# Down products of a mixture-of-experts tail from rounded operands, high and low parts side by side

### Which function is being tuned?

```python
def _forward(x3, ...):
    idx, w = _route(x, router_w, router_b, corr_bias)
    c = (jax.nn.one_hot(idx, E, dtype=w.dtype) * w[..., None]).sum(1)
    h = jax.nn.silu(jnp.einsum('th,ehi->tei', x, gWg) + gbg) * (jnp.einsum('th,ehi->tei', x, gWu) + gbu)
    out_e = jnp.einsum('tei,eih->teh', h, gWd) + gbd      # down product, H = 192
    moe_out = jnp.einsum('te,teh->th', c, out_e)
    hs = jax.nn.silu(x @ sWg + sbg) * (x @ sWu + sbu)
    shared = hs @ sWd + sbd
    return (moe_out + shared).reshape(orig_shape)
...
h = h + _L0_ffn_ref(_layernorm(h, axis=-1), ...)
```

### Which lines change?

For blocks 0 to 10 (`SPLIT_MB` = 11) both operands of the down product are split. ScalarE rounds `hid` to `hid_hi` and VectorE forms `hid_lo`; the down weights are split in three parts into `down_sides`, whose columns 0 to 191 are the high part and 192 to 383 the remainder. Each tile then takes one matmul of `hid_hi` with all 384 columns and one of `hid_lo` with the high 192, both float32r. Every tile has a PSUM bank of its own (3 to 7), so from step 13 gates and ups share banks 0 to 2 in rotation, and an up product waits for the gated values of the unit before it. At step 26 VectorE adds the low side (columns 192 to 383) to the tokens, in three instructions, before the last three blocks go on in float32 in columns 0 to 191. Buffers for the routing weights and the transposed scores move into tiles that are free by then.

```diff
+SPLIT_MB = MB - 3
+DOWN_PARTS = [(0, 4), (4, 8), (8, SPLIT_MB)]
+def gate_bank(u):
+    return u % 2 if u < ROUTE_AT else (1, 2, 0)[(u - ROUTE_AT) % 3]
+def up_bank(u):
+    return 2 + u % 2 if u < ROUTE_AT else (0, 1, 2)[(u - ROUTE_AT) % 3]
...
             def up(u):
...
+                if u >= ROUTE_AT:
+                    pe.wait_ge(s_gated, u)
+                elif u >= 2:
+                    up_taken(u - 2)
...
+                if m < SPLIT_MB:
+                    pe.wait_ge(s_down_lo, 1 + [m < b for _, b in DOWN_PARTS].index(True))
+                if m == SPLIT_MB:
+                    pe.wait_ge(s_summed, (NT + 1) // 2)
                 for t in tiles:
                     a, n = TILES[t]
-                    last = pe.matmul(gather(t), hid[0:r, m % BLOCK_SLOTS, a:a + n], down_raw[0:r, m, :],
-                                     start=(m == 0 and t % 2 == 0), stop=(m == MB - 1), skip_group_check=True)
+                    o, k = ps[0:n, 3 + t, 0:2 * D], m % BLOCK_SLOTS
+                    if m < SPLIT_MB:
+                        pe.matmul(o, hid_hi[0:r, k, a:a + n], down_sides[0:r, m, :],
+                                  start=(m == 0), stop=(m == SPLIT_MB - 1), skip_group_check=True)
+                        last = pe.matmul(o[:, 0:D], hid_lo[0:r, k, a:a + n], down_sides[0:r, m, 0:D],
+                                         start=False, stop=False, skip_group_check=True)
+                    else:
+                        last = pe.matmul(o[:, 0:D], hid[0:r, k, a:a + n], down_raw[0:r, m, :],
+                                         start=False, stop=(m == MB - 1), skip_group_check=True)
...
+            def high_hid(w):                                   # ScalarE, one step after the weighing
+                m, j = UNITS[WEIGHED[w]]
+                a, n = PARTS[j]
+                act.wait_ge(s_hid, w - N_SHARED_UNITS + 1)
+                act.activation(hid_hi[:, m % BLOCK_SLOTS, a:a + n], hid[:, m % BLOCK_SLOTS, a:a + n],
+                               ACT.Copy).then_inc(s_hid_hi, 1)
...
+            def low_hid(w):                                    # VectorE, the same step
+                m, j = UNITS[WEIGHED[w]]
+                a, n = PARTS[j]
+                dve.wait_ge(s_hid_hi, SHARED_MB + w - N_SHARED_UNITS + 1)
+                k = m % BLOCK_SLOTS
+                dve.tensor_tensor(hid_lo[:, k, a:a + n], hid[:, k, a:a + n], hid_hi[:, k, a:a + n].bitcast(f32),
+                                  ALU.subtract).then_inc(s_hid_lo, 1)
...
+            def add_low_side(t):
+                tiles, n = min(2, NT - t), TILES[t][1]
+                dve.wait_ge(s_block_down, SPLIT_MB)
+                dve.tensor_tensor(h2_tok[0:n, t:t + tiles, :], ps[0:n, 3 + t:3 + t + tiles, D:2 * D],
+                                  h2_tok[0:n, t:t + tiles, :], ALU.add).then_inc(s_summed, 1)
...
+                if step == SUM_AT:
+                    add_low_side(0)
                 if 2 <= step < NU:
                     gated(step)
+                if step == SUM_AT:
+                    add_low_side(2)
...
                 if 1 <= step < NU and step not in BY_POOL:
                     times_up(step)
+                if step == SUM_AT:
+                    add_low_side(4)
```

More of the change, by code:

```diff
@@ L119 @@
 LATE_W = NU - 2
+SUM_AT = max(step for step, downs in DOWN_AT.items() for m, _ in downs if m == SPLIT_MB - 1) + 1
+SPLIT_W = FIRST_OF[SPLIT_MB]
 def experts_of(m):
@@ L185, in tower @@
         attn = sb("attn", [128, 2, T])
-        scoresT = sb("scoresT", [EXPERTS, T])
+        scoresT = h_tok[0:EXPERTS, :, :].rearrange("p t d -> p (t d)")[:, 0:T]
         scores = sb("scores", [128, NT, EXPERTS])
@@ L205, in tower @@
         c_slots += [w[:, i, :].bitcast(f32) for w in (xw_hi, xw_lo) for i in range(2)]
-        c_own = sb("c_own", [128, ROUTED_MB - len(c_slots), T])
-        c_slots += [c_own[:, i, :] for i in range(ROUTED_MB - len(c_slots))]
+        c_slots += [attn[:, i, :] for i in range(2)]
+        c_slots += [kv_tok[:, :, :].rearrange("p s d -> p (s d)")[:, 0:T]]
         sig_g = sb("sig_g", [128, S_SLOTS, PART_MAX])
@@ L212, in tower, with gate_ps, up_ps @@
         hid = sb("hid", [128, BLOCK_SLOTS, T])
+        hid_hi = sb("hid_hi", [128, BLOCK_SLOTS, T], f32r)
+        hid_lo = sb("hid_lo", [128, BLOCK_SLOTS, T], f32r)
+        down_sides = sb("down_sides", [128, SPLIT_MB, 2 * D], f32r)
         c_rows = hid[C_ROW:C_COLS, BIAS_BLOCK, :]
+        def gate_ps(u):
+            return ps[0:rows_of(UNITS[u][0]), gate_bank(u), 0:PARTS[UNITS[u][1]][1]]
+        def up_ps(u):
+            return ps[0:rows_of(UNITS[u][0]), up_bank(u), 0:PARTS[UNITS[u][1]][1]]
         def made(u):
@@ L270, in tower @@
         s_hid_late = sem("s_hid_late")
+        s_down_hi, s_down_lo = sem("s_down_hi"), sem("s_down_lo")
+        s_hid_hi, s_hid_lo = sem("s_hid_hi"), sem("s_hid_lo")
+        s_summed = sem("s_summed")
         s_up_copied, s_prod_pool = sem("s_up_copied"), sem("s_prod_pool")
@@ L514, in turn_scores, with hidden @@
                 last.then_inc(s_scores_ps, 1)
-            def hidden(u, at, bank, done):
+            def hidden(u, at, o, done):
                 m, j = UNITS[u]
@@ L522, in hidden @@
                 hi, lo = moe_hi[:, m % MOE_SLOTS, :], moe_lo[:, m % MOE_SLOTS, :]
-                product(ps[0:r, bank + u % 2, 0:n],
+                product(o,
                         [hi[:, at:at + r], hi[:, at + r:at + 2 * r]], [lo[:, at:at + r], lo[:, at + r:at + 2 * r]],
@@ L536, in gate, with up_taken @@
                     pe.wait_ge(s_xT, 2 * NT)
-                if u >= 2:
+                if u > ROUTE_AT:
+                    up_taken(u - 2)
+                elif u >= 2:
                     pe.wait_ge(s_gated, u - 1)
-                hidden(u, 0, 0, s_gate)
-            def up(u):
[L542 to L548, removed]
+                hidden(u, 0, gate_ps(u), s_gate)
+            def up_taken(u):
+                if u in BY_POOL:
+                    pe.wait_ge(s_up_copied, BY_POOL.index(u) + 1)
+                else:
+                    pe.wait_ge(s_prod, by_vector(u))
+            def up(u):
+                if u >= ROUTE_AT:
+                    pe.wait_ge(s_gated, u)
+                elif u >= 2:
+                    up_taken(u - 2)
+                hidden(u, 2, up_ps(u), s_up)
             def turn_combine():
@@ L555, in turn_combine @@
                 last.then_inc(s_combine_ps, 1)
-            def gather(t):
-                return ps[0:TILES[t][1], 4 + t // 2, D * (t % 2):D * (t % 2 + 1)]
             def down(m, tiles):
@@ L565, in down @@
                 if m < SHARED_MB:
[L566 to L569, removed]
+                    pe.wait_ge(s_hid_lo, m + 1)
                     if m == 0:
-                        pe.wait_ge(s_down_in, 16)
-                    if m == BIAS_BLOCK:
                         pe.wait_ge(s_c_rows, 2)
-                        pe.wait_ge(s_down_b, 32)
+                elif m < SPLIT_MB:
+                    pe.wait_ge(s_hid_lo, SHARED_MB + upto - N_SHARED_UNITS + 1)
                 elif upto >= LATE_W:
@@ L727, in sigmoid @@
                     act.wait_ge(s_gated, u - S_SLOTS + 1)
-                act.activation(sig_g[0:r, u % S_SLOTS, 0:n], ps[0:r, u % 2, 0:n], ACT.Sigmoid,
+                act.activation(sig_g[0:r, u % S_SLOTS, 0:n], gate_ps(u), ACT.Sigmoid,
                                bias=col("gate_b")[0:r, m:m + 1]).then_inc(s_sig, 1)
@@ L735, in scores_of, with high_down, high_shared @@
                                bias=col("router_b")[0:EXPERTS, :]).then_inc(s_scoresT, 1)
+            def high_down(i):
+                a, b = DOWN_PARTS[i]
+                act.wait_ge(s_down_in, 16)
+                act.wait_ge(s_down_b, 32)
+                act.activation(down_sides[:, a:b, 0:D], down_raw[:, a:b, :], ACT.Copy).then_inc(s_down_hi, 1)
+            def high_shared(m):
+                r = C_COLS if m == BIAS_BLOCK else rows_of(m)
+                for u in (UNITS.index((m, 0)), UNITS.index((m, 1))):
+                    act.wait_ge(s_prod, by_vector(u))
+                    if u in BY_POOL:
+                        act.wait_ge(s_prod_pool, BY_POOL.index(u) + 1)
+                if m == BIAS_BLOCK:
+                    act.wait_ge(s_c_rows, 2)
+                act.activation(hid_hi[0:r, m, :], hid[0:r, m, :], ACT.Copy).then_inc(s_hid_hi, 1)
+            def high_hid(w):
[4 more added lines that the diff above has]
+                               ACT.Copy).then_inc(s_hid_hi, 1)
             def copy_up(u):
@@ L743, in copy_up @@
                     act.wait_ge(s_prod_pool, i - UP_SLOTS + 1)
-                act.activation(up_b[0:r, i % UP_SLOTS, 0:n], ps[0:r, 2 + u % 2, 0:n], ACT.Identity,
+                act.activation(up_b[0:r, i % UP_SLOTS, 0:n], up_ps(u), ACT.Identity,
                                bias=col("up_b")[0:r, m:m + 1]).then_inc(s_up_copied, 1)
@@ L782, in _ @@
             copy_kv(7)
+            high_down(0)
             take_attn(1, 0)
```

(48 more changed lines are left out.)

### What did one profiled run look like?

The page is one execution under the profiler, slowest core; times in us unless marked ns, Lnnn a source line. Parts: engine busy times, 40 slices in busy tenths (PEclk is TensorE's granted clock), DMA queues, the critical chain, the costliest instruction groups (busy, mean ns, idle before and its releaser), DMA issues.

```text
span 118.8 us, 2261 instructions
## 1 busy us (share of the span) xinstructions
PE 109.9 (92%) x758; PEld 100.8 (85%) x758; DVE 61.9 (52%) x194; ACT 45.3 (38%) x113; POOL 65.7 (55%) x106
## 2 busy tenths in 40 slices
PE   6969986998999999999998989999999999999990
PEld 2649965987899798888987979999999999999980
DVE  0046999527701496698469493527333333333821
ACT  4000654654475305455657558315313131111100
POOL 8101686509599434444444896399994949423000
PEclk9999999999999999999999999999999999999999
DMA  3999999300006650000006000377895000000005
GB/s 95 321 372 360 403 384 358 158 4 3 0 8 186 177 170 0 6 0 0 0 0 177 0 8 10 116 246 253 238 254 125 0 0 0 0 6 0 0 0 153
DMA packets 6940, 13.63 MB, mean 115 GB/s; under 512 B 1377, under 2 KB 3330, under 8 KB 6802
## 3 DMA queue, kind: packets, MB, share of 16 engines
q1 hardware_dynamic: 6930, 13.50, 35.4%
HBM read 13.01 MB, written 0.49 MB: 114 GB/s over the span
## 4 chain that ended last, share of the span: by engine, by line
PE 74%; DVE 9%; DMA 5%; issue 4%; POOL 2%; ACT 2%; SPq 2%; DVEq 0%; POOLq 0%; ACTq 0%
PE ps L374 34%; PE ps L581 19%; PE ps L399 7%; PE ps L479 5%; DMA patch_sb<-in_patches 5%; PE ps L461 4%; PE ps L415 2%; PE ps L496 2%; DVE h_tok L1039 1%; DVE stats L988 1%; DVE choice L1150 1%; ACT sig_g L728 1%; DVE marked L1178 1%; SPq L293 1%; SPq L298 1%
## 5 line engine op out<-in xcount | busy, mean ns | idle before, releaser
L374 PE MATMUL ps<-x1T,moe_hi 128*128 128x256 f32 (+3 forms) x168 | 40.8, 311 | 1.3 <-DVE wide L1116 0.9
L374 PE MATMUL ps<-x1T,moe_lo 128*128 128x256 f32 (+3 forms) x112 | 32.5, 298 | 0.0
L374 PEld LDWEIGHTS ps<-x1T,moe_hi 128*128 128x128 f32 (+1 forms) x168 | 28.2, 185 | 2.6 <-issue 1.9
L1116 DVE SCALAR_TENSOR_TENSOR wide<-ps,small_sb,sig_g 128x256 f32<-128x256 f32 (+3 forms) x28 | 14.5, 523 | 26.9 <-ACT sig_g L728 26.9
L728 ACT ACTIVATE sig_g<-ps,small_sb 128x256 f32<-128x256 f32 (+3 forms) x28 | 14.2, 506 | 30.6 <-PE ps L374 30.5
L581 PE MATMUL ps<-patch_sb,hid 128*128 128x192 f32 (+3 forms) x140 | 24.7, 326 | 0.0
L581 PEld LDWEIGHTS ps<-patch_sb,hid 128*128 128x128 f32 (+3 forms) x140 | 22.1, 182 | 0.2
L828 POOL TENSOR_TENSOR moe_lo<-moe_raw,moe_hi 128x512 fp32r<-128x512 f32 (+1 forms) x14 | 17.2, 1237 | 9.1 <-ACT moe_hi L695 9.0
L374 PEld LDWEIGHTS ps<-x1T,moe_lo 128*128 128x128 f32 (+1 forms) x112 | 20.7, 185 | 0.1
L841 POOL TENSOR_TENSOR root<-root,half_power 128x1 f32<-128x1 f32 (+1 forms) x10 | 5.5, 551 | 14.4 <-DVE root L1000 14.4
L399 PEld LDWEIGHTS ps<-patch_sb 128*128 128x128 f32 (+1 forms) x60 | 10.2, 194 | 2.8 <-DMA patch_sb<-in_patches 1.3
(11 more groups left out here) (101 smaller groups left out, 156.4 us busy)
## 6 DMA issues: line engine op xcount, KB each, us to landing
moe_raw<-in_moe_w SPq DMA_DIRECT2D x7, 512.0 KB, 3.8
patch_sb<-in_down_w SPq DMA_DIRECT2D x1, 1344.0 KB, 6.0
patch_sb<-in_patches SPq DMA_DIRECT2D x3, 384.0 KB, 6.0
patch_sb<-in_patch_w SPq DMA_DIRECT2D x2, 288.0 KB, 3.4
patch_sb<-c_dram SPq DMA_DIRECT2D x2, 222.0 KB, 3.1
xw_hi<-c_dram SPq DMA_DIRECT2D x2, 222.0 KB, 4.1
c_own<-c_dram SPq DMA_DIRECT2D x2, 222.0 KB, 5.1
small_sb<-in_small SPq DMA_DIRECT2D x1, 422.5 KB, 6.2
```

What stands on the lines that cost most here:

```text
L374: last = pe.matmul(o, a, b, start=(i == 0), stop=(i == len(terms) - 1))
L1116: dve.scalar_tensor_tensor(out=prod[0:r, u % T_SLOTS, 0:n], in0=ps[0:r, u % 2, 0:n], scalar=col("gate_b")[0:r, m:m + 1], in1=sig_g[0:r, u ...
```

### How fast was the old version?

| | before |
|---|---|
| median of 3 runs | 121.91 us |
| profiled execution | 120.63 us, span 118.8 us |
| TensorE matmul busy | 109.9 us (92%) |
| VectorE, ScalarE, GpSimd busy | 61.9, 45.3, 65.7 us |
| down products (L581) | 140 records, 24.7 us |
| granted TensorE clock | 0.998 of full speed |

### What did the forecast say?

TensorE was taken to bound the kernel where the change acts; 3.2 us gained over eleven blocks less 0.9 us given back (0.6 and about 0.3) left 2.3 us, so about 119.6 us, range 118.0 to 123.0.

### Did it help?

Slower: a run takes 3.3% more time than it did.

The changed kernel takes 125.88 us (median of 4 runs, 124.83 to 127.47) against 121.8 us for the kernel before beside it: a ratio of 1.033, 95% interval 1.0206 to 1.0454. It is slower, outside the forecast range of 118.0 to 123.0 us. The profiled executions took 124.83 us (span 123.0) and 120.63 us (span 118.8).

The account below looks back on a forecast made before the run.

Parts of the forecast that it names:

- the claim that rounding and subtracting the routed rows: In the routed blocks, rounding and remainder at about 0.9 us a step on each of two half-idle engines would fit.
- two split matmuls a tile are cheaper than the float32 product: Down product of eleven blocks on TensorE: 1.33 us a block instead of 1.62, 0.29 us less each, 3.2 us in all.
- the forecast 0.09 us: Split matmul of 192 columns in the down product: 0.09 us by the 0.44 ns per column slope, the open term.
- The splitting of the weights and shared rows in steps 12 to 14 and the banks shared by gates and ups: Steps 12 to 14: splitting on VectorE and ScalarE, and ups waiting for the gate of the unit before, cost about 0.3 us.
- The wait for the additions of the low side: Step 26: block 11's down product waits for three VectorE additions, about 3.3 us against 2.7 of gate and up, costing 0.6.
- The strongest way to a slower kernel that was named: Down product: a 192-column split matmul costs 0.32 us, a block 2.5 us, the kernel some 131 us; chance about one in five.

Follow-up runs that it names:

- the shortened multiplications: The changed kernel with GpSimd's multiplications by the routing weights cut to 8 columns in blocks 2 to 10, VectorE's subtractions whole: 122.98 us, ratio 1.0198.

### Why was the prediction wrong?

The kernel was forecast at 119.6 us, 2.3 us faster, and measured at 125.88 us against 121.8 us.

**The cause.** The step that failed was the claim that rounding and subtracting the routed rows, "about 0.9 us a step on each of two half-idle engines", would fit beside the rest. The 0.9 us held for VectorE alone and failed beside GpSimd. VectorE forms the remainder with an instruction that reads two operands in SBUF, in a stage in which GpSimd is busy for 23.6 of 28 us (82 to 110 us). A step has a pair of these subtractions, of 256 and of 336 columns. Alone, the pair took 0.83 us; beside one 1.38 us instruction of GpSimd it took 1.93 us, because the second one took 1.60 us instead of 0.50 and ended only 0.36 us after GpSimd. With most of GpSimd's instructions of this stage cut to 8 columns and every subtraction kept, the kernel took 1.0011 times the time before (0.9966 to 1.0057), and with the subtractions left out 1.0025 times (0.998 to 1.0069); the changed kernel took 1.033 times. By the traces from step 13 on, the changed kernel takes 4.55 us more than without the subtractions, and 3.9 of them go away with GpSimd quiet and the subtractions kept. The rows did not come earlier by that: VectorE began the first pair 11.0 us after the start of step 13 in the changed kernel and with GpSimd quiet, and took 2.64 us for it beside GpSimd and 0.84 without.

The Trainium skill, SBUF — State Buffer, Who interferes with whom, says that a VectorE instruction with two SBUF inputs contends with a GpSimd instruction that reads SBUF, and calls the port pair that the two engines share an exclusive lock. The trace agrees: subtractions of 336 columns averaged 1284 ns in the changed kernel and 645 ns with GpSimd nearly silent, while VectorE's instructions that read PSUM kept their 0.57 us next to GpSimd.

**How the delay reached the end.** By the spans of the profiled executions, the changed kernel loses 4.2 us to the one without the routed subtractions. From the start of step 13 to the first routed down product it takes 1.98 us more, most of it TensorE's wait of 1.81 us. Then the product and the next gate and up take 4.25 us for 2.60, 1.65 us more, nearly all of it the clock, which is at about half behind that wait. In the blocks that follow VectorE ends its pair of subtractions 0.05 us ahead of the next down product and so sets the pace: 20.49 us for 19.58, 0.9 us. Step 13 began 0.35 us earlier. With dummy matmuls in the wait the clock stayed full in the trace and that stretch took 2.71 us, but the kernel's times did not show it (1.0387 times the time before, 1.0274 to 1.0501), so the clock's share of the loss in the measured times is open.

**The matmuls.** That two split matmuls a tile are cheaper than the float32 product was right; its size was too large. The matmul of 192 split columns ran at the forecast 0.09 us. The one of 384 columns ahead of it took 0.20 us and not 0.175, so a block costs 1.39 us and not 1.33, and with its gate and up 0.21 us less than before and not 0.29: eleven blocks give 2.3 us and not 3.2.

**The waits around the start.** The splitting of the weights and shared rows in steps 12 to 14 and the banks shared by gates and ups were put at 0.3 us together and cost about 1.8. TensorE stood 1.26 us at the first down product, for the remainder of the down weights; with that remainder formed at step 5 the stretch from step 13 to the first routed block shrank from 13.72 to 12.34 us and the kernel took 1.0215 times the time before. The two VectorE subtractions behind the wait took 1.32 and 1.49 us; the same sizes of work took 0.76 us (81 partitions) and 0.95 us later on. That GpSimd was in their way too is likely (its own two multiplications at that place took 2.14 us for 1.61 before) but was not isolated. The shared use of three banks for gates and ups cost about 0.3 us: one unit of 256 columns took 1.47 us for 1.17, as its up product began only when VectorE had gated the unit before it.

**The end.** The wait for the additions of the low side was put at 0.6 us; with the routed remainders left out, the stretch from the eleventh block on was 0.27 us longer than before although that block had saved 0.2, so about 0.5. This term held.

**The sum without the main cause.** 2.3 us gained, 1.8 and 0.5 given back: nothing is left. That is what the run without the routed subtractions measured (120.84 against 120.65 us). With the first remainder of the down weights formed early as well the trace was 0.9 us shorter, but the ratio was 0.9992 (0.9952 to 1.0032). So two steps failed: the subtractions that were to fit made the kernel slower, and without them the mis-sized matmuls and first waits would still have left no forecast gain. The strongest way to a slower kernel that was named, a slow rate of narrow split matmuls, was the wrong one: one of 192 columns starts 0.09 us before the next.

### What carries over to other kernels?

Before putting elementwise work on a half-idle VectorE, look at what GpSimd does in the same microseconds: an instruction with two SBUF operands has to be priced as it runs beside GpSimd, here 1.60 us for 336 columns against 0.50 us alone. An idle share says nothing of a chain: ask which instruction the next matmul will wait for, and how its time changes beside what runs there. A saving of 0.2 us a step on the bounding engine is easily eaten by the first waits, here 1.8 us, so price the filling of the new pipeline as carefully as its steady state.

### What did the runs show that was not expected?

- One wait of 1.81 us on TensorE was followed by some 3.4 us at about half the granted clock (0.57 on average over 86 to 90 us); the stretch behind it lasted 4.25 us, and 2.71 us in four other traces with the subtractions, in which the clock stayed full. Waits of 1.08, 1.16 and 1.26 us were not followed by a slow clock.
- A matmul of 384 split columns takes 0.175 us behind others of its shape, and 0.20 us when matmuls of 384 and of 192 columns alternate.
- A subtraction of 336 columns, 0.50 us alone, ended 0.36 us after the GpSimd instruction that it had met, in the changed kernel (98.71 against 98.35 us) as with the shortened multiplications (90.99 against 90.63). So most of its work came after GpSimd's: it was held rather than slowed evenly.
